# Mamba-style layer with a gated FFN: the first two output tiles of a batch leave VectorE for ScalarE and GpSimd

## The chip, the cores and the metric

One core of one Trainium2 chip runs the whole program in one launch. The metric is the device time in microseconds, the median of the timed runs. The instructions work on five queues: TensorE (PE, with its weight loads PEld), VectorE (DVE), ScalarE (ACT), GpSimd (POOL) and SyncE (SP), which here issues every DMA. The engines meet only at semaphores: `wait_ge` on one, `then_inc` on the other.

## The reference

Eight batches of 512 tokens with 512 features (u) pass two blocks in float32:

```python
zxbcdt = u @ in_proj_w.T
xBC = silu(causal_conv(xBC, 4 taps) + conv_b)
dt = softplus(dt_raw + dt_bias)
y = chunked_scan(x, dt, A, B, C) + x * D
yg = y * silu(z)
yn = yg * rsqrt(mean(yg * yg) + 1e-5) * norm_weight
x = layernorm(u + yn @ out_proj_w.T)
h = silu(x @ w_gate.T) * (x @ w_up.T)
x = layernorm(x + rmsnorm(h @ w_down.T))
```

The scan goes through chunks of 64 tokens. The weights of the second block are FP4 words with a scale for each group of 128. The change touches one line of this, the first layernorm: with r = rsqrt(mean square) of a token, it needs o * r + u (o is a row of the output projection), then mean and variance of that row, then (value - mean) / sqrt(variance + 1e-5).

## The kernel before, in words

The program has two phases. The first, up to about 1,390 us of the profiled span, treats the batches one after the other. `body(st)` is written once for each engine, and walks through 32 slots (`SLOTS`, numbered n): chunk c = n // 4 of the scan, group g = n % 4 of the heads. In the slots of batch b each engine also does the input projection and convolution of batch b + 1, and the output projection of batch b. The program holds the body three times: for batch 0, in a loop for batches 1 to 6, and for the last batch, which has nothing to project. The second phase is the FFN, which the change leaves as it is.

The order of each engine's queue is written out by hand. The table `BODY_USES` says in which slot TensorE fills one of the two PSUM banks `ps_in`: `q0` to `q2` are the sums of squares of the tokens of an output tile, `o0` to `o2` the output projections of 128 tokens each (16 matmuls, L794), `x0` to `x7` the projections that the convolution takes. o0 stands in slot 14, o1 in slot 22, o2 in slot 30, and q3, o3 in the tail behind the slots. The two banks alternate: a tile's bank must be emptied before the next but one is filled, and the semaphore `in_free` tells it.

What runs on each engine in a slot, as far as it matters here:
- DVE: at g = 0 `y_all` (L1396, adds the chunk's products in PSUM to y); `mixing` (L1360, decay times gb, 128x512, both in SBUF), for slot n + 2; at g = 0 `add_state` (L1375, twice); at g = 2 `y_before` (L1386, L1390); `use_in(st, n - 1)`, which takes what TensorE filled one slot before: `taps` (L1271, three taps of the convolution from PSUM) or `norm_tile` (L1418 to L1423) of an output tile; then `norm_tile_end` (L1428) of the tile of slot n - 2; then parts of softplus and cumulative sums (`dt_second`, L1288 to L1312; `dt_third`, L1320 to L1324) or of the FP4 decoding (`decode`, L1337 to L1352).
- POOL: `to_end` (L1660), `gate` (L1684), `decay_state` (L1666), `skip_term` (L1674), `sum_squares` (L1692 to L1694), and small powers of 128x1: `root` (L1702, r of a token) and `ln_root` (L1706, 1 / sqrt of the variance).
- ACT: `exp_group` (L1077), `aux` (L1059, L1064), `square` (L1071), and `take_conv` (L1016), which empties a convolution bank.
- SP: `store_x1` stores a finished tile from `res` (L567), `load_res` (L562) loads the residual into one of its two halves. They stand in the slot of o0 and o1, so SP stands there until the tile is normalised.

```python
v.scalar_tensor_tensor(res[:, i, :], ps_in[bk][:, :], rinv[:, tt:tt + 1], res[:, i, :],
                       ALU.mult, ALU.add).then_inc(in_free[bk], 1)
v.tensor_scalar(res[:, i, :], res[:, i, :], mv[:, i, 0:1], rstd[:, i:i + 1],
                ALU.subtract, ALU.mult).then_inc(x1_done, 1)
```

The first is L1418, in `norm_tile`, the second L1428, in `norm_tile_end`. Between them lie `bn_stats` (L1421), `bn_aggr` (L1422), the small sum (L1423), and `ln_root` on POOL.

Of the kernel before, what the change touches and what calls it, by code (L numbers as in the profile page):

```python
# [29 lines left out]
P = 128  # L30
# [44 lines left out]
TAIL = {"pro": ["x7", "z0"] + HEAD, "body": ["x7", "z0", "o3", "q3"] + HEAD, "last": ["o3", "q3"]}  # L75
AUX_ORDER = (0, 2, 1)
# [117 lines left out]
def build(nc, u_t, u_tok, w_in_t, conv_w, conv_b, dt_bias, a_log, d_skip, norm_w, w_out_t,  # L194
# [3 lines left out]
    with ctx:  # L198
# [88 lines left out]
        rstd = sb("rstd", [P, 2])  # L287
        wmax = sb("wmax", [P, 2 * KT])
# [8 lines left out]
        fw_lo = sb("fw_lo", [P, 2, DEC], F16)  # L297
        p1.close()
# [117 lines left out]
        rstd_done = sem("rstd_done")  # L416
        x1_done = sem("x1_done")
# [66 lines left out]
        def _(sp):  # L484
# [171 lines left out]
            def body(st):  # L656
# [5 lines left out]
                for n in range(SLOTS):  # L662
# [18 lines left out]
                    for tt in range(2):  # L681
                        if f"o{tt}" in st.at(n):
                            store_x1(b, tt)
                            load_res(b, tt + 2)
# [288 lines left out]
        def _(act):  # L973
# [74 lines left out]

            def aux(b, c, at):
# [29 lines left out]
            def body(st):  # L1079
                b = st.scan  # L1080
                for n in range(SLOTS):
# [9 lines left out]
                    use_in(st, n)  # L1091
                    if st.proj is not None and n == 7:
                        exp_dt(st.proj)
# [137 lines left out]
        def _(dve):  # L1231
# [175 lines left out]

            def norm_tile(st, tt):
# [4 lines left out]
                ch = Chain(dve, ln_chain, 12, b)  # L1413
                ch.k = 3 * tt
# [6 lines left out]
                ch.step(v.bn_stats(bn[:, i, :], res[:, i, :]), settled)  # L1421
                ch.step(v.bn_aggr(mv[:, i, :], bn[:, i, :]))  # L1422
                v.tensor_scalar(mv[:, i, 1:2], mv[:, i, 1:2], 1e-5, None, ALU.add).then_inc(ln_chain, 1)  # L1423
# [7 lines left out]
            def use_in(st, slot):  # L1431
                for name in st.at(slot):
                    if name in CONV_TILES:
                        taps(st, name)
                    elif name[0] == "q":
                        mean_square(st, int(name[1]))
                    elif name[0] == "o":
                        if int(name[1]) == TT - 1:
                            mean_square(st, TT - 1)
                        norm_tile(st, int(name[1]))  # L1440
# [7 lines left out]
            def body(st):  # L1448
# [3 lines left out]
                for n in range(SLOTS):  # L1452
# [16 lines left out]
                    for tt in range(TT - 2):  # L1469
                        if f"o{tt}" in st.at(n - 2):  # L1470
                            norm_tile_end(st, tt)
# [31 lines left out]
            v.memset(half[:, :], -0.5)  # L1503
            dve.wait_ge(w_xb_in, KT * 16)
# [138 lines left out]
        def _(pool):  # L1643
# [63 lines left out]

            def body(st):
                b = st.scan
                skip_term(b, 0)  # L1710
                for n in range(SLOTS):
# [13 lines left out]
                    for tt in range(TT):  # L1725
                        if n > 0 and f"q{tt}" in st.at(n - 1):
                            root(st, tt)
                        if n > 0 and f"o{tt}" in st.at(n - 1):
                            ln_root(b, tt)
                gate(st, NC - 1)  # L1730
# [133 lines left out]
```

## Time and profile before

| what | us |
|---|---|
| median of 3 runs | 1950.24 |
| lowest, highest | 1948.11, 1953.44 |
| the profiled execution's own time | 1956.19 |
| its span, first to last instruction | 1954.3 |
| PE busy | 1720.0 |
| DVE busy | 1419.7 |
| POOL busy | 1002.5 |
| ACT busy | 938.2 |

Busy times are sums over the whole span, and phases with different limits lie in them. A wait is put down to what ended last before it. In a timeline two numbers stand ahead of each instruction, its start and how long it took; an instruction of DVE or POOL whose row overlaps the next one's was still finishing. The time of an instruction includes what it waited for inside the engine.

### The profile page before, as it was taken

The numbers are of one execution on the slowest core, as the hardware profiler recorded it, in microseconds if no ns is written. First come the engines' busy times: TensorE is split into PE (matmuls) and PEld (weight loads), VectorE is DVE, ScalarE is ACT, GpSimd is POOL, SyncE is SP. The second block draws the span as 40 slices with busy tenths as digits, with TensorE's granted clock in tenths as the row PEclk, the third lists the DMA queues.
The fourth block names the chain that finished last, engine by engine and source line by source line (L and its number), as shares of the span: only waits on it lengthen the run. The fifth ranks groups of instructions, "written<-read, shape, count | busy, mean of one in ns | idle before, by whom it ended". The sixth has DMA issues, their size and how long they took to land.

```text
span 1954.3 us, 37182 instructions
## 1 busy us (share of the span) xinstructions
PE 1720.0 (88%) x11168; PEld 886.9 (45%) x11168; DVE 1419.7 (73%) x2295; ACT 938.2 (48%) x1647; POOL 1002.5 (51%) x1031
## 2 busy tenths in 40 slices
PE   2688889798888888988888897988799999999998
PEld 1244445445444454554454454455344444444443
DVE  6758757858766876686776688597677777777775
ACT  2463253344335426343533533442576666666662
POOL 0045436525444543552554365276577676777774
PEclk9898998898898888888889888987899999999999
DMA  6110140122014013112301401363011111011111
GB/s 208 48 47 26 41 98 19 39 61 73 24 41 110 26 35 79 39 38 49 90 25 41 98 26 41 70 186 54 33 33 55 33 55 45 33 54 54 33 34 54
DMA packets 214679, 109.66 MB, mean 56 GB/s; under 512 B 133796, under 2 KB 185696, under 8 KB 214496
## 3 DMA queue, kind: packets, MB, share of 16 engines
q1 hardware_dynamic: 214496, 107.37, 20.7%
q8 instruction: 97, 1.59, 0.4%
q14 instruction: 86, 0.70, 0.1%
HBM read 80.57 MB, written 26.76 MB: 55 GB/s over the span
## 4 chain that ended last, share of the span: by engine, by line
PE 56%; DVE 25%; issue 9%; SPq 4%; DMA 2%; ACT 2%; DVEq 1%; POOL 0%; ACTq 0%; POOLq 0%
PE ps_in L794 12%; PE ps_in L926 7%; PE ps_in L772 7%; PE ps_yo L941 6%; PE ps_yd L941 6%; PE ps_yo L852 5%; DVE pre L1271 5%; PE ps_s L926 4%; PE ps_t L926 4%; DVE mix L1360 4%; DVE state L1375 2%; PE ps_t L819 1%; SPq L543 1%; DVE res L1428 1%; PE ps_d L830 1%
## 5 line engine op out<-in xcount | busy, mean ns | idle before, releaser
L1077 ACT ACTIVATE decay<-ps_d 128x512 f32<-128x512 f32 x256 | 151.8, 593 | 333.2 <-PE ps_d L830 267.8
L772 PE MATMUL ps_in<-u_hi,w_hi 128*128 128x512 f16 (+1 forms) x608 | 238.0, 391 | 55.7 <-DVE u_lo L1258 34.1
L1360 DVE TENSOR_TENSOR mix<-decay,gb 128x512 f32<-128x512 f32 x256 | 227.1, 892 | 63.0 <-PE ps_yd L842 30.3
L1660 POOL TENSOR_TENSOR xend<-xpad,decay 128x256 f32<-128x256 f32 x256 | 180.7, 726 | 160.0 <-PE ps_yo L865 132.4
L794 PE MATMUL ps_in<-w_out,zg 128*128 128x512 f32 x512 | 253.0, 651 | 6.1 <-DVE pre L1271 6.1
L772 PE MATMUL ps_in<-u_lo,w_hi 128*128 128x512 f16 (+1 forms) x608 | 237.4, 390 | 0.0
L772 PE MATMUL ps_in<-u_hi,w_lo 128*128 128x512 f16 (+1 forms) x608 | 236.7, 389 | 0.0
L1752 POOL TENSOR_TENSOR gate_sum<-gate_sum,gate_part 128x512 f32<-128x512 f32 x88 | 142.2, 1616 | 104.6 <-DVE gate_part L1581 104.2
L1271 DVE SCALAR_TENSOR_TENSOR pre<-ps_in,cws,pre 128x511 f32<-128x511 f32 (+2 forms) x240 | 178.9, 746 | 8.6 <-ACT pre L1016 2.8
L794 PEld LDWEIGHTS ps_in<-w_out,zg 128*128 128x128 f32 x512 | 107.6, 217 | 133.3 <-issue 124.5
L852 PE MATMUL ps_yo<-bc,state 128*128 128x64 f32 x896 | 152.2, 341 | 16.9 <-DVE state L1375 16.8
L1016 ACT ACTIVATE pre<-ps_in,cb,cws 128x512 f32<-128x512 f32 x80 | 62.2, 778 | 207.2 <-PE ps_in L772 207.1
L852 PEld LDWEIGHTS ps_yo<-bc,state 128*128 128x128 f32 x896 | 143.3, 251 | 25.7 <-DVE state L1375 22.7
L842 PE MATMUL ps_yd<-mix,xpad 128*32 128x64 f32 x4096 | 99.8, 248 | 61.5 <-DVE y L1396 60.3
L926 PE MATMUL ps_in<-xt_hi,gu_w 128*128 128x512 f16 x352 | 134.7, 383 | 6.8 <-DVE gate_sum L1581 2.5
L926 PE MATMUL ps_in<-xt_lo,gu_w 128*128 128x512 f16 x352 | 134.5, 382 | 0.0
L842 PEld LDWEIGHTS ps_yd<-mix,xpad 128*32 128x32 f32 x4096 | 76.4, 126 | 111.3 <-issue 104.5
L830 PE MATMUL ps_d<-rhs_d,lhs_d 94*128 94x512 bf16 x256 | 109.2, 427 | 15.9 <-DMA lhs_d<-ld_dram 15.3
L772 PEld LDWEIGHTS ps_in<-u_hi,w_hi 128*128 128x128 f16 (+1 forms) x608 | 61.9, 102 | 134.1 <-issue 52.3
L1684 POOL TENSOR_TENSOR zg<-y,zg 128x512 f32<-128x512 f32 x64 | 93.2, 1456 | 55.3 <-DVE y L1396 54.7
L1752 POOL TENSOR_TENSOR up_sum<-up_sum,up_part 128x512 f32<-128x512 f32 x88 | 113.0, 1284 | 14.7 <-DVE up_part L1581 14.1
L1418 DVE SCALAR_TENSOR_TENSOR res<-ps_in,rinv,res 128x512 f32<-128x512 f32 x32 | 24.0, 751 | 118.8 <-PE ps_in L794 112.9
(182 smaller groups left out, 3844.3 us busy)
## 6 DMA issues: line engine op xcount, KB each, us to landing
ebc<-e_dram SPq DMA_DIRECT2D x256, 64.0 KB, 2.6
u<-u_t SPq DMA_DIRECT2D x9, 1024.0 KB, 5.2
res<-u_tok SPq DMA_DIRECT2D x32, 256.0 KB, 2.7
x_dram<-res SPq DMA_DIRECT2D x32, 256.0 KB, 2.0
xa<-x_dram SPq DMA_DIRECT2D x8, 1024.0 KB, 5.7
xr<-x_dram SPq DMA_DIRECT2D x32, 256.0 KB, 2.6
out<-xr SPq DMA_DIRECT2D x32, 256.0 KB, 2.0
fw_words<-gu_words SPq DMA_DIRECT2D x32, 176.0 KB, 3.0
```

Of the source, the lines that this page charges most:

```text
L772: last = mm(ps_in[bk][0:m, :], w[:, k, col:col + m], u[:, k, :], start=(k == 0 and j == 0), stop=(k == KT - 1 and j == 2))
L794: last = mm(ps_in[bk][:, :], zg[:, k, tt * P:(tt + 1) * P], w_out[:, k, :], start=(k == 0), stop=(k == CT - 1))
L830: mm(ps_d[n % 2][:, :].rearrange("p (k t) -> p k t", k=CT), lhs_d[0:94, c % 2, g, :], rhs_d[0:94, c % 2, g * CT:(g + 1) * CT, :], start=Tr ...
L842: last = mm(ps_yd[strip * 32:(strip + 1) * 32, tile * CH:(tile + 1) * CH], xpad[:, c % 2, g * CT + e, :], mix[:, g, e, :], start=True, sto ...
L852: last = mm(ps_yo[:, k * CH:(k + 1) * CH], state[:, k * P:(k + 1) * P], bc[:, 1, c * CH:(c + 1) * CH], start=True, stop=True)
L926: last = mm(ps_gu[u % len(ps_gu)][:, :], gu_w[:, g, col:col + P], x[p.par][:, g, :], start=(j == 0), stop=(j == 1))
L941: last = mm(ps_n[tt % 2][:, :], h[par][:, k, tt * P:(tt + 1) * P], w[:, k, :], start=(step == 0), stop=(step == TILE_MMS - 1))
L1077: ac(decay[:, n % NG, :, :].rearrange("p a b -> p (a b)"), ps_d[n % 2][:, :], ACT.Exp).then_inc(e_done, 1)
L1271: ins = v.scalar_tensor_tensor(pre[:, m, d:L], ps_in[bk][:, 0:L - d], cws[:, m, k:k + 1], pre[:, m, d:L], ALU.mult, ALU.add)
L1360: v.tensor_tensor(mix[:, n % NG, :, :], decay[:, n % NG, :, :], gb[:, c % 2, 0:CH].unsqueeze(1).broadcast_to([P, CT, CH]), ALU.mult).then_ ...
L1660: g_.tensor_tensor(xend[:, pairs, :], xpad[:, c % 2, pairs, :], decay[:, g, :, CH - 1:CH].broadcast_to([P, CT, 2 * HD]), ALU.mult).then_in ...
L1752: g_.tensor_tensor(to[:, buf, :], to[:, buf, :], part[:, buf, :], ALU.add).then_inc(part_done, 1)
```

## The change

The tiles o0 and o1 of every batch take another way. ACT takes the bank with the factor r into a new tile `out_t` (one slot after the projection's), POOL adds the residual (two after), DVE keeps `bn_stats`, `bn_aggr` and the small sum (three after), POOL makes 1 / sqrt of the variance and the negative mean times it, in two more small operations (four after), ACT normalises with scale and bias (five after), and SP stores the tile and loads the next residual (six after). Tiles 2 and 3 stay as they were. Slots are counted by six constants.

```diff
+OUT_TAKE, OUT_ADD, OUT_STATS, OUT_ROOT, OUT_END, OUT_STORE = 1, 2, 3, 4, 5, 6
...
                     for tt in range(2):
-                        if f"o{tt}" in st.at(n):
+                        if f"o{tt}" in st.at(n - OUT_STORE):
                             store_x1(b, tt)
                             load_res(b, tt + 2)
...
+            def take_out(st, tt):
+
+                b = st.scan
+                bk, _, full = st.bank(f"o{tt}")
+                act.wait_ge(in_full[bk], full)
+                act.wait_ge(rinv_done, b * TT + tt + 1)
+                need(act, out_added, b * 2 + tt)
+                ac(out_t[:, :], ps_in[bk][:, :], ACT.Identity, scale=rinv[:, tt:tt + 1]).then_inc(in_free[bk], 1)
+
+            def norm_out(b, tt):
+                act.wait_ge(nmean_done, (b * 2 + tt + 1) * 2)
+                ac(res[:, tt, :], res[:, tt, :], ACT.Identity, bias=nmean[:, tt:tt + 1], scale=rstd[:, tt:tt + 1])\
+                    .then_inc(x1_done, 1)
...
                     use_in(st, n)
+                    for tt in range(2):
+                        if f"o{tt}" in st.at(n - OUT_TAKE):
+                            take_out(st, tt)
+                        if f"o{tt}" in st.at(n - OUT_END):
+                            norm_out(b, tt)
...
-                        norm_tile(st, int(name[1]))
+                        if int(name[1]) >= 2:
+                            norm_tile(st, int(name[1]))
...
-                    for tt in range(TT - 2):
-                        if f"o{tt}" in st.at(n - 2):
-                            norm_tile_end(st, tt)
+                    for tt in range(2):
+                        if f"o{tt}" in st.at(n - OUT_STATS):
+                            dve.wait_ge(out_added, b * 2 + tt + 1)
+                            out_stats(b, tt)
...
+            def add_out(st, tt):
+                b = st.scan
+                bk, _, full = st.bank(f"o{tt}")
+                pool.wait_ge(in_free[bk], full)
+                pool.wait_ge(res_in[tt], b * 32 + 16)
+                g_.tensor_tensor(res[:, tt, :], res[:, tt, :], out_t[:, :], ALU.add).then_inc(out_added, 1)
+
+            def neg_mean(b, tt):
+                pool.wait_ge(ln_chain, b * 12 + 3 * tt + 3)
+                g_.tensor_tensor(nmean[:, tt:tt + 1], mv[:, tt, 0:1], minus[:, :], ALU.mult).then_inc(nmean_done, 1)
+                pool.wait_ge(rstd_done, b * TT + tt + 1)
+                pool.wait_ge(nmean_done, (b * 2 + tt) * 2 + 1)
+                g_.tensor_tensor(nmean[:, tt:tt + 1], nmean[:, tt:tt + 1], rstd[:, tt:tt + 1], ALU.mult).then_inc(nmean_done, 1)
...
-                        if n > 0 and f"o{tt}" in st.at(n - 1):
+                        if tt == 2 and f"o{tt}" in st.at(n - 1):
                             ln_root(b, tt)
+                        if tt < 2 and f"o{tt}" in st.at(n - OUT_ADD):
+                            add_out(st, tt)
+                        if tt < 2 and f"o{tt}" in st.at(n - OUT_ROOT):
+                            ln_root(b, tt)
+                            neg_mean(b, tt)
```

`out_stats` holds the three statistics instructions that `norm_tile` had, and `norm_tile` calls it for tiles 2 and 3.

How this moves the queues, at tile 0 of a batch. On POOL, slots 15 to 19; xend is `to_end`, zg `gate`, y `skip_term`. Before:

```order
38 L1693 TENSOR_TENSOR sq<-sq 128x128
39 L1694 TENSOR_TENSOR ssum<-sq 128x64
40 L1706 TENSOR_TENSOR rstd<-mv,half 128x1
41 L1660 TENSOR_TENSOR xend<-xpad,decay 128x256 x3
42 L1684 TENSOR_TENSOR zg<-y,zg 128x8x64
43 L1666 TENSOR_TENSOR state_d<-state,dec 128x1024
44 L1660 TENSOR_TENSOR xend<-xpad,decay 128x256
45 L1674 TENSOR_TENSOR y<-xs,dskip 128x512
46 L1692 TENSOR_TENSOR sq<-sq 128x256
```

And in the changed program:

```order
40 L1692 TENSOR_TENSOR xend<-xpad,decay 128x256 x2
41 L1745 TENSOR_TENSOR res<-res,out_t 128x512
42 L1692 TENSOR_TENSOR xend<-xpad,decay 128x256
43 L1716 TENSOR_TENSOR zg<-y,zg 128x8x64
44 L1698 TENSOR_TENSOR state_d<-state,dec 128x1024
45 L1692 TENSOR_TENSOR xend<-xpad,decay 128x256
46 L1706 TENSOR_TENSOR y<-xs,dskip 128x512
47 L1738 TENSOR_TENSOR rstd<-mv,half 128x1
48 L1749 TENSOR_TENSOR nmean<-mv,minus 128x1
49 L1752 TENSOR_TENSOR nmean<-nmean,rstd 128x1
50 L1724 TENSOR_TENSOR sq<-sq 128x256
```

The small power has left its place ahead of the three xend, the add stands between the second and the third of them, ahead of zg and state_d, and three small operations stand ahead of the sums of squares.

On DVE, slots 16 to 18, before:

```order
155 L1375 TENSOR_TENSOR state<-ps_yo,state_d 128x32x16
156 L1271 SCALAR_TENSOR_TENSOR pre<-ps_in,cws,pre 128x511
157 L1271 SCALAR_TENSOR_TENSOR pre<-ps_in,cws,pre 128x510
158 L1271 SCALAR_TENSOR_TENSOR pre<-ps_in,cws,pre 128x509
159 L1428 TENSOR_SCALAR res<-res,mv,rstd 128x512
160 L1360 TENSOR_TENSOR mix<-decay,gb 128x512
161 L1299 SCALAR_TENSOR_TENSOR dtd<-dtd,dtb 128x256
162 L1300 SCALAR_TENSOR_TENSOR dtd<-dta,dtd 128x256
```

And now:

```order
155 L1296 SCALAR_TENSOR_TENSOR pre<-ps_in,cws,pre 128x509
156 L1385 TENSOR_TENSOR mix<-decay,gb 128x512
157 L1437 BN_STATS bn<-res 128x6
158 L1438 BN_AGGR mv<-bn 128x2
159 L1439 TENSOR_SCALAR mv<-mv 128x1
160 L1324 SCALAR_TENSOR_TENSOR dtd<-dtd,dtb 128x256
161 L1325 SCALAR_TENSOR_TENSOR dtd<-dta,dtd 128x256
```

The normalising TENSOR_SCALAR ahead of mix is gone, and the statistics, which stood ahead of y_all in slot 15, now stand between mix and the dt chain.

## Rows read from the trace of the kernel before

**Rows 1.** The page: the chain that ended last, shares by engine.
```profile
PE 56%; DVE 25%; issue 9%; SPq 4%; DMA 2%; ACT 2%; DVEq 1%; POOL 0%; ACTq 0%; POOLq 0%
```
**Rows 2.** Windows of batch 3: us, busy us of PE, PEld, DVE, ACT, POOL.
```profile
663.70:682.70 19.00, 13.92 (x162) 8.20 (x161) 18.12 (x28) 10.23 (x19) 12.68 (x14) 0.91 0.22 62
682.70:700.90 18.20, 18.20 (x92) 10.29 (x92) 13.09 (x24) 5.26 (x12) 7.44 (x9) 0.81 0.00 0
700.90:718.20 17.30, 12.42 (x153) 7.27 (x152) 16.99 (x25) 5.67 (x12) 13.05 (x14) 0.96 0.19 53
```
**Rows 3.** Timeline of PE: within and from_before behind tile 0's stretch.
```profile
680.98 1.08 PE L842 MATMUL ps_yd<-mix,xpad 128*32 128x64 f32 x32 [2.49 <-DVE y L1396]
682.69 3.67 PE L852 MATMUL ps_yo<-bc,state 128*128 128x64 f32 x16 [0.62 <-DVE state L1375]
```
**Rows 4.** Timeline of DVE, slots 16 to 20 of batch 3.
```profile
667.20 1.78 DVE L1428 TENSOR_SCALAR res<-res,mv,rstd 128x512 f32<-128x512 f32 x1
668.91 1.11 DVE L1360 TENSOR_TENSOR mix<-decay,gb 128x512 f32<-128x512 f32 x1
669.94 1.26 DVE L1299 SCALAR_TENSOR_TENSOR dtd<-dtd,dtb 128x256 f32<-128x256 f32 x1
...
673.02 0.69 DVE L1360 TENSOR_TENSOR mix<-decay,gb 128x512 f32<-128x512 f32 x1 [0.30 <-DVE dtb L1303]
...
677.18 0.78 DVE L1360 TENSOR_TENSOR mix<-decay,gb 128x512 f32<-128x512 f32 x1
...
680.15 0.68 DVE L1396 TENSOR_TENSOR y<-ps_yd,y 128x512 f32<-128x512 f32 x1
```
**Rows 5.** Timeline of POOL, the same slots.
```profile
663.70 1.81 POOL L1660 TENSOR_TENSOR xend<-xpad,decay 128x256 f32<-128x256 f32 x3 [2.49 <-PE ps_yo L865]
665.46 1.27 POOL L1684 TENSOR_TENSOR zg<-y,zg 128x512 f32<-128x512 f32 x1
666.69 2.01 POOL L1666 TENSOR_TENSOR state_d<-state,dec 128x1024 f32<-128x1024 f32 x1
668.66 0.81 POOL L1660 TENSOR_TENSOR xend<-xpad,decay 128x256 f32<-128x256 f32 x1
669.43 1.49 POOL L1674 TENSOR_TENSOR y<-xs,dskip 128x512 f32<-128x512 f32 x1
```
**Rows 6.** Timeline of DVE around tile 1, slots 23 to 28.
```profile
695.71 0.75 DVE L1418 SCALAR_TENSOR_TENSOR res<-ps_in,rinv,res 128x512 f32<-128x512 f32 x1 [4.21 <-PE ps_in L794]
696.49 0.69 DVE L1421 BATCH_NORM_STATS2 bn<-res 128x6 f32<-128x512 f32 x1
...
697.65 0.42 DVE L1320 TENSOR_TENSOR dtc<-dtc,dte 128x256 f32<-128x256 f32 x1
...
699.69 0.69 DVE L1396 TENSOR_TENSOR y<-ps_yd,y 128x512 f32<-128x512 f32 x1
...
704.34 1.79 DVE L1428 TENSOR_SCALAR res<-res,mv,rstd 128x512 f32<-128x512 f32 x1
706.05 1.11 DVE L1360 TENSOR_TENSOR mix<-decay,gb 128x512 f32<-128x512 f32 x1
...
715.71 0.69 DVE L1396 TENSOR_TENSOR y<-ps_yd,y 128x512 f32<-128x512 f32 x1
```
**Rows 7.** The last batch, DVE.
```profile
1309.56 0.75 DVE L1418 SCALAR_TENSOR_TENSOR res<-ps_in,rinv,res 128x512 f32<-128x512 f32 x1 [0.28 <-PE ps_in L794]
```
**Rows 8.** Groups by line: count, busy us, mean ns of one, idle before.
```profile
L1186 ACT ACTIVATE gate_part<-ps_in,gs 128x512 f32<-128x512 f32 x88 | 60.4, 687 | 22.2 <-PE ps_in L926 22.1
...
L1752 POOL TENSOR_TENSOR up_sum<-up_sum,up_part 128x512 f32<-128x512 f32 x88 | 113.0, 1284 | 14.7 <-DVE up_part L1581 14.1
```
**Rows 9.** A small POOL power, and a DVE operation that starts under it.
```profile
685.60 0.65 POOL L1702 TENSOR_TENSOR rinv<-msv,half 128x1 f32<-128x1 f32 x1 [0.89 <-DVE msv L1406]
...
685.87 0.34 DVE L1340 TENSOR_SCALAR fw_mag<-fw_words 128x352 int32<-128x352 int32 x1
```
**Rows 10.** The SP queue in slot 29.
```profile
721.57 0.35 SPq L582 DMA_DIRECT2D fw_words<-gu_words  x1
```

More of the change, by code:

```diff
@@ L287, in build @@
         rstd = sb("rstd", [P, 2])
+        minus = sb("minus", [P, 1])
+        nmean = sb("nmean", [P, 2])
         wmax = sb("wmax", [P, 2 * KT])
@@ L297, in build @@
         fw_lo = sb("fw_lo", [P, 2, DEC], F16)
+        out_t = sb("out_t", [P, DM])
         p1.close()
@@ L416, in build @@
         rstd_done = sem("rstd_done")
+        out_added = sem("out_added")
+        nmean_done = sem("nmean_done")
         x1_done = sem("x1_done")
@@ L1406, in mean_square, with out_stats @@
                 v.tensor_scalar(msv[:, tt:tt + 1], src[:, 0:1], 1.0 / DI, 1e-5, ALU.mult, ALU.add).then_inc(free, 1)
+            def out_stats(b, tt):
+                i = tt % 2
+                ch = Chain(dve, ln_chain, 12, b)
+                ch.k = 3 * tt
+                ch.step(v.bn_stats(bn[:, i, :], res[:, i, :]), settled)
+                ch.step(v.bn_aggr(mv[:, i, :], bn[:, i, :]))
+                v.tensor_scalar(mv[:, i, 1:2], mv[:, i, 1:2], 1e-5, None, ALU.add).then_inc(ln_chain, 1)
             def norm_tile(st, tt):
@@ L1412, in norm_tile @@
                 i = tt % 2
-                ch = Chain(dve, ln_chain, 12, b)
-                ch.k = 3 * tt
                 dve.wait_ge(in_full[bk], full)
@@ L1420, in norm_tile @@
                 dve.wait_ge(in_free[bk], full)
-                ch.step(v.bn_stats(bn[:, i, :], res[:, i, :]), settled)
-                ch.step(v.bn_aggr(mv[:, i, :], bn[:, i, :]))
-                v.tensor_scalar(mv[:, i, 1:2], mv[:, i, 1:2], 1e-5, None, ALU.add).then_inc(ln_chain, 1)
+                out_stats(b, tt)
             def norm_tile_end(st, tt):
@@ L1468, in body @@
                         use_in(st, n - 1)
-                    for tt in range(TT - 2):
-                        if f"o{tt}" in st.at(n - 2):
-                            norm_tile_end(st, tt)
+                    for tt in range(2):
+                        if f"o{tt}" in st.at(n - OUT_STATS):
+                            dve.wait_ge(out_added, b * 2 + tt + 1)
+                            out_stats(b, tt)
                     if st.proj is not None:
@@ L1503, in _ @@
             v.memset(half[:, :], -0.5)
+            v.memset(minus[:, :], -1.0)
             dve.wait_ge(w_xb_in, KT * 16)
```

## The prediction

> **What bounds the kernel now.** I read the shares of the chain first: PE 56%, DVE 25%, and POOL and ACT next to nothing [rows 1]. The two are limits in turn, so the place of an edit decides. The windows of one batch show it [rows 2]: where TensorE runs an output projection (682.70 to 700.90) it is busy for 18.20 of 18.20 us and DVE for 13.09; in the stretch ahead of it, 663.70 to 682.70, DVE is busy for 18.12 of 19.00 and POOL for 12.68, and the like from 700.90 to 718.20 (16.99 and 13.05 of 17.30). TensorE waits there: 2.49 us for DVE's y_all, then for its state [rows 3]. So in slots 16 to 20 and 24 to 28 every microsecond of DVE moves the batch. All that the change moves lies in or beside these two stretches, once per tile and batch.
>
> The timelines of DVE and POOL are to be laid beside each other [rows 4, 5]. POOL's state_d runs 666.69 to 668.70. DVE's normalising operation asks at 667.20 and ends at 668.98, 0.28 behind it. The mix asks at 668.91; POOL's xend ends at 669.47, the mix at 670.02, 0.55 later. The dtd asks at 669.94; POOL's y ends at 670.92, the dtd at 671.20, again 0.28 later. Alone a mix takes 0.69, and an operation of 256 elements 0.42 [rows 4, 6]. So a DVE operation that reads and writes SBUF waits out a running POOL operation, then the next POOL operation waits for it: they take turns, and the time of the two adds up. Taps and state, which read PSUM, do not wait.
>
> A page of the Trainium skill says the same of the port pair that the two engines share (SBUF — State Buffer, Who interferes with whom): DVE operations with two SBUF inputs, or in a mode with two ports, and GpSimd operations lock each other out for the whole instruction. It speaks against moving an add to GpSimd.
>
> **The change part by part, tile 0 of a batch.**
>
> *Leaves slot 15:* res from the bank, 0.75 (tile 1's, [rows 6]), and the statistics. DVE stood idle ahead of it and TensorE's products end only later, so this gives almost nothing. At tile 1 DVE idles 4.21 us for the bank; its y_all then comes at 699.69 where TensorE's next product keeps the state from being much earlier. I credit 0.1.
>
> *Leaves slot 16:* the normalising operation, 1.78 at 667.20 and 1.79 at 704.34 [rows 4, 6], on the path.
>
> *Comes to slot 17, on the path:* the statistics: 0.69 for bn_stats, with aggregation, small sum and their waits 1.16 (696.49 to the next operation at 697.65, [rows 6]). They read one SBUF operand; nothing in slots 15 and 23 shows them under POOL, so between 1.16 and, behind a state_d of 2.0, 3.2; I take 1.16, the one that is shown.
>
> *Comes to POOL:* an add of 128x512 in SBUF, 1.28 by the same form [rows 8], between the second and third xend. Its data are there: ACT takes the bank behind its convolution tile, at about 662.7. Then three small operations, 0.55 each at the least, 0.65 in the row of one under DVE [rows 9]. Before, one of the three stood in an idle stretch.
>
> Now the walk, with the turns above. POOL: xend, xend from 663.70, 0.60 each, to 664.9; add to 666.2; xend to 666.8; gate, 1.27, to 668.1 [rows 5]. DVE asks for its mix at 667.2, as it did for the normalising operation, and gets it at 668.1, to 668.65. Then state_d, 2.0, to 670.55, and under it the statistics to 669.75. dtd asks there, ends at 670.85: **0.35 earlier** than before (671.20). So 1.78 went, 1.16 came, and the gate's collision cost the rest. But POOL is 1.9 us later than it was, with the xend, y (1.04) and small ones still ahead: the next dtd waits for xend, to 671.65, the one after for y, and the mix of 673.02 asks at 673.35: **0.35 later**. y of L1390 then waits for the first sum of squares, 0.6; after the taps, which are free, POOL is at its xends until 678.25, and the mix that asked at 677.18 ends at 678.85 in place of 677.96. y_all comes at about 681.05 in place of 680.15: **+0.9**.
>
> *Tile 1, the same way.* Taps to 704.35; add to 703.35, xend to 703.95, gate to 705.2; mix to 705.8 (before: normalising to 706.13, mix to 707.16); statistics to 706.9 under state_d, which runs to 707.7; the decoding's operation behind it to 707.9, which is 0.4 earlier; then mix behind xend +0.1, y behind y +0.3, and in slots 26 to 28 the sums of squares and xends, moved by add and small ones, stand before four decoding operations each: y_all at 716.4 in place of 715.71: **+0.7**.
>
> *The small operations.* I let them block nobody: at 685.87 a DVE operation runs its 0.34 under one of 0.65 [rows 9]. By the skill's rule (same page and section) each would hold the pair for its whole instruction; the row differs, so the row is taken.
>
> *ACT* gets 0.69 [rows 8] in slots 15 and 23 and about as much in 19 and 27, where it is busy for 10.23 of 19.00 us [rows 2]: one exponential and one copy come 0.7 later, which nobody waits for at once. Cost 0, between -0.1 and 0.3 per tile if TensorE's transposes feel it. If ACT had to wait for nmean behind POOL, exponents for two slots later would be next; they have several us.
>
> *SP* no longer stands in slots 14 and 22. The partial sums leave up to 12 us earlier, but the rows for the next batch wait for the decoding of slot 29 (its load goes at 721.57, [rows 10]), as before. The store of tile 1 now stands in slot 28, with its tile ready near 712. Cost 0; without these 9 us of cover the next batch's rows would be late.
>
> **The sum.** 0.9 + 0.7 - 0.1 = 1.5 us per batch, times 7 = 10.5. In the last batch the bank's operation is on the path (idle ahead of it only 0.28, [rows 7]), and there is no convolution; moving 1.96 us out of slot 15 gives part of it, up to TensorE's state product; I take -1. Together **+9.5 us**. The profiled execution took 1956.19 for a span of 1954.3, so it would be 1965.7; the median of the runs is 5.95 lower, which gives 1959.7, say **1960**. A measurement of this kernel tells some 0.3%, 5.9 us, from no change.
>
> **The rivals.**
>
> *Faster: the new collisions do not come.* If the add is quite hidden under the taps and POOL's delay meets no more DVE operations than its old order did, each tile saves 1.78 - 1.16 = 0.6, sixteen times 10 us: 1940. For it: POOL idles for a third of the stretch. Against: DVE idles for less than 1 us of it, so any later POOL operation meets one. The far end, with statistics hidden as well, would be 16 x 1.78 = 28 us, 1922; they stand in the middle of the busy stretch, so I give it next to nothing.
>
> *No change:* the two effects cancel, -5.9 to +5.9, if only half of the later collisions come: 1950.
>
> *Slower by much: POOL becomes the bound.* If the small operations block too, 3 x 0.55 less what the path already waits, about 1 us per tile, the sum is 9.5 + 16 = 25 us: 1976. It decides where a small operation starts ahead of a DVE operation of two SBUF operands and that one's row grows beyond 0.69. This is the skill's rule above, and its other page (Perfetto Trace Analysis, Optimizing Scalar/DVE Operations) says in the same sense that offloading between those two engines might not help.
>
> *The change does not do what it says:* a late bank. ACT takes o0 behind x1, up to 1.5 us after DVE could; the next user of the bank comes in slot 17, at 664.2, so it has the time. Price 0, and no chance of its own.
>
> **How the numbers follow.** The forecast (1956 to 1970) 0.48, faster 0.22, no change 0.20, much slower 0.10. Faster by over 0.3%: 0.22; within: 0.20; slower: 0.58. Forecast and no change alone are 0.68; the range must reach most of faster and part of much slower: 1940 to 1975.
>
> **What would show it.** DVE's busy time falls by the 32 removed operations' sum less longer mixes; POOL's rises by 16 x (1.28 + 1.1), about 38 us. The mixes behind the taps of tile 0 should take 1.4 us. From 663.7 in batch 3, y_all of slot 20 should come 17.4 us after the first state operation rather than 16.4; if it comes in 16 or less, the collisions are wrong. Mixes that stay at their old length, or statistics of 0.69 with idle around them, would make the forecast fall; statistics above 1 us under state_d would put it higher. A row of SP in slot 30 later than DVE's slot 29 would show a queue that I costed at nothing.

## The result, and the profile after

The changed kernel takes **1963.97 us** (median of four runs, 1960.95 to 1965.73), the kernel before in the same measurement 1949.66 (1948.11 to 1953.44): **1.0069** of it, 95% interval 1.005 to 1.0088. The profiled execution took 1965.73 for a span of 1963.9. That is slower, and the total was forecast within 4 us; but the runs below show that it is the sum of other terms than those predicted. The two profiled executions lie 9.5 us apart and the medians 14.3, because the kernel before was profiled in an execution 6.5 us above its median and the changed one 1.8 above; what follows accounts for the 9.5, not for the rest.

The page of the changed kernel (busy times, and the chain that ended last):

```profile
PE 1707.3 (87%) x11168; PEld 881.6 (45%) x11168; DVE 1393.8 (71%) x2264; ACT 955.9 (49%) x1679; POOL 1041.3 (53%) x1079
...
PE 61%; DVE 22%; issue 9%; ACT 3%; SPq 2%; DMA 2%; DVEq 1%; POOL 1%; ACTq 0%; POOLq 0%
```

The change does what it says: VectorE's busy time falls by 25.9 us (1419.7 before), GpSimd's rises by 38.8 (1002.5 before; 38 was forecast). DVE's share of the chain falls from 25% to 22%; ACT's goes from 2% to 3% and POOL's from 0% to 1% [rows 1].

To see where the time went, each batch was cut at the same operations of VectorE, by its timeline: the first state operation of a chunk (S) and the output addition y_all (Y). Us per batch, before and after; batches 1 to 6 run in the loop:

| stretch | holds | before | after | sum over 8 batches |
|---|---|---|---|---|
| S of slot 4 to S of slot 16 | first chunks | 50.1 to 54.6 in batches 0 to 6 | 49.9 to 52.2 | -8.2 |
| S of slot 16 to Y of slot 20 | tile 0 | 16.38 to 16.41 in the loop | 16.86 to 16.88 | +3.6 (last batch +0.9 of it) |
| S of slot 24 to Y of slot 28 | tile 1 | 14.79 to 14.80 in the loop | 14.46 to 14.47 in the loop | -1.7 |
| last Y to the next S | end of a batch, loop's back edge | 43.7 to 44.0 | batches 1 to 5: 45.9 to 47.3; 0 and 6: 43.8, 43.9 | +12.3 |
| Y of slot 28 to the last Y, last batch | | 16.69 | 20.73 | +4.0 |
| the rest, prologue included | | | | -0.1 |

Sum +9.9 us by the last addition of the last batch (1370.2 before, 1380.1 after). The windows of batch 3, the same stretches as in [rows 2]:

```profile
668.50:687.50 19.00, 13.87 (x161) 8.19 (x160) 17.97 (x29) 10.37 (x20) 15.54 (x18) 0.91 0.22 62
687.50:705.90 18.40, 17.96 (x92) 10.15 (x92) 11.93 (x21) 6.17 (x13) 7.01 (x9) 0.81 0.08 18
705.90:722.90 17.00, 12.35 (x153) 7.17 (x152) 16.43 (x26) 6.35 (x13) 16.07 (x18) 0.96 0.19 54
```

The fifth busy time, POOL's, is the one that moves: 12.68 to 15.54 us of 19.00, and 13.05 of 17.30 to 16.07 of 17.00. In the third stretch GpSimd idles for less than 1 us.

**Tile 0.** VectorE's timeline in slots 16 to 20 of batch 3, to lay beside [rows 4]:

```profile
668.53 0.69 DVE L1400 TENSOR_TENSOR state<-ps_s,state_d 128x512 f32<-128x512 f32 x1 [0.65 <-PE ps_yo L871]
...
671.96 1.32 DVE L1385 TENSOR_TENSOR mix<-decay,gb 128x512 f32<-128x512 f32 x1
673.21 0.68 DVE L1437 BATCH_NORM_STATS2 bn<-res 128x6 f32<-128x512 f32 x1
...
674.33 1.10 DVE L1324 SCALAR_TENSOR_TENSOR dtd<-dtd,dtb 128x256 f32<-128x256 f32 x1
...
677.94 0.69 DVE L1385 TENSOR_TENSOR mix<-decay,gb 128x512 f32<-128x512 f32 x1 [0.30 <-DVE dtb L1328]
...
679.27 0.69 DVE L1415 TENSOR_TENSOR y<-y,yoff 128x512 f32<-128x512 f32 x1
...
682.10 0.68 DVE L1385 TENSOR_TENSOR mix<-decay,gb 128x512 f32<-128x512 f32 x1
682.70 1.12 DVE L1332 TENSOR_TENSOR_SCAN dte<-mask,dtb 128x256 f32<-128x256 bf16 x1
...
685.40 0.68 DVE L1421 TENSOR_TENSOR y<-ps_yd,y 128x512 f32<-128x512 f32 x1
```

and GpSimd's, beside [rows 5]:

```profile
669.64 1.27 POOL L1745 TENSOR_TENSOR res<-res,out_t 128x512 f32<-128x512 f32 x1
...
672.68 2.47 POOL L1698 TENSOR_TENSOR state_d<-state,dec 128x1024 f32<-128x1024 f32 x1
...
677.07 0.61 POOL L1738 TENSOR_TENSOR rstd<-mv,half 128x1 f32<-128x1 f32 x1
677.64 0.19 POOL L1749 TENSOR_TENSOR nmean<-mv,minus 128x1 f32<-128x1 f32 x1
677.90 0.19 POOL L1752 TENSOR_TENSOR nmean<-nmean,rstd 128x1 f32<-128x1 f32 x1
678.04 1.18 POOL L1724 TENSOR_TENSOR sq<-sq 128x256 f32<-128x256 f32 x1
679.30 0.98 POOL L1725 TENSOR_TENSOR sq<-sq 128x128 f32<-128x128 f32 x1
```

The mix behind the taps takes 1.32 us, held by the gate. State_d, which asks while that mix still runs, takes 2.47 us instead of 2.01 [rows 5], and the statistics, 1.12 us from 673.21 to the next operation at 674.33, run beside it. Up to there the forecast walk holds. Later it doesn't. The mix at 677.94 starts beside the second nmean operation and runs its plain 0.69 us; the first sum of squares, which asks at 678.04, is the one that waits (1.18 us). It has ended, at 679.22, when the y of L1415 asks at 679.27 and runs its plain 0.69; the second sum waits for that y in turn (0.98).

**The loop's end.** This is where most of the time comes from. ScalarE's timeline at the end of batch 3, before and after:

```profile
765.21 0.69 ACT L1040 ACTIVATE zg<-ps_in,uundo 128x512 f32<-128x512 f32 x1 [1.90 <-PE ps_in L772]
765.91 1.28 ACT L1077 ACT_TABLE_LOAD   x1
```

```profile
769.99 0.69 ACT L1046 ACTIVATE zg<-ps_in,uundo 128x512 f32<-128x512 f32 x1 [1.90 <-PE ps_in L778]
774.11 1.28 ACT L1097 ACT_TABLE_LOAD   x1 [3.43 <-DVE mix L1385]
```

The table load follows the last z tile at once before; after, 3.43 us pass. The releaser that the row names (a mix) had long been done. The trace also holds the branch that closes the loop, under the z tile: before, the next record of ScalarE's own follows it after 0.21 to 0.23 us in all five passes, in the changed kernel after 3.06 to 3.85. The first exponentials and the xpad of the next batch are late by as much, and TensorE waits for that xpad. The waits of TensorE over the window 776 to 831, before and after, show it, and what pays a part back:

```profile
PE ps_d L830 <- DMA lhs_d<-ld_dram: 2.9, 1, 2.9
```

```profile
PE ps_t L827 <- ACT xpad L1079: 5.9, 1, 5.9
```

Before, TensorE waits 2.9 us for the lhs_d load in the first chunks of that batch; after, it comes late enough to find it there. From 120 to 1400 us its waits for lhs_d fall from 15.3 to 5.6 us, and those for xpad rise from 15.6 to 32.6. The stall adds 12.3 us and 8.2 come back in the stretch of the lhs_d loads. That stretch scatters: it sums to 397.4 to 404.9 us in the eight traces of this study without the stall and to 394.2 to 397.1 in the five with it. The two stretches together average 708.7 us without and 715.7 with it, so the net price of the stall is nearer 7 us than the 4 of this one pair.

A thing that no computation explains changed too, the queue that brings instructions (packets, MB, share), before and after:

```profile
q14 instruction: 86, 0.70, 0.1%
```

```profile
q14 instruction: 110, 0.89, 0.2%
```

24 packets of 8 KB more. The stall shows behind batches 1 to 5 only, where the loop branches back; between batch 0 and 1, and 6 and 7, where no branch is taken backwards, it doesn't. That gave the theory: the cause is where ScalarE's loop lies among its instructions, and nothing that it computes.

**The last batch.** Its work on TensorE between chunks is shorter (no projection of a next batch), and the chain that ended last goes through GpSimd, in order of time (start, us, what):

```profile
1351.34 0.58 POOL xend L1692
1351.93 1.72 POOL res L1745
...
1358.92 1.45 POOL y L1706
1360.37 0.96 POOL rstd L1738
...
1361.82 0.69 POOL sq L1724
...
1363.48 0.59 PE ps_in L792 x2
```

Before, the same place of the chain goes through VectorE:

```profile
1354.09 0.73 DVE mix L1360
...
1355.35 0.69 DVE state L1375
...
1356.08 3.68 PE ps_yo L852 x16
```

### The profile page after: what moved, and what is told of

Its sections match the earlier page's. It is cut to its first block, busy times and chain, and to the rows that moved or that the text cites. A ratio compares the mean times of both kernels' runs of the same rounds, so it can differ in the third digit from the quotient of the medians.

```text
span 1963.9 us, 37287 instructions
## 1 busy us (share of the span) xinstructions
PE 1707.3 (87%) x11168; PEld 881.6 (45%) x11168; DVE 1393.8 (71%) x2264; ACT 955.9 (49%) x1679; POOL 1041.3 (53%) x1079
## 4 chain that ended last, share of the span: by engine, by line
PE 61%; DVE 22%; issue 9%; ACT 3%; SPq 2%; DMA 2%; DVEq 1%; POOL 1%; ACTq 0%; POOLq 0%
PE ps_in L800 13%; PE ps_in L778 10%; PE ps_in L932 7%; PE ps_yo L947 6%; PE ps_yd L947 6%; PE ps_yo L858 5%; DVE pre L1296 5%; PE ps_s L932 4%; DVE mix L1385 4%; PE ps_t L932 4%; DVE state L1400 2%; PE ps_t L825 2%; PE ps_d L836 2%; PE ps_s L871 1%; PE ps_yd L848 1%
## 5 line engine op out<-in xcount | busy, mean ns | idle before, releaser
L858 PE MATMUL ps_yo<-bc,state 128*128 128x64 f32 x896 | 152.2, 341 | 15.3 <-DVE state L1400 15.3
L1421 DVE TENSOR_TENSOR y<-ps_yd,y 128x512 f32<-128x512 f32 x64 | 44.1, 689 | 107.2 <-PE ps_yd L848 106.7
```

The lines of the kernel that those rows point to most:

```text
L858: last = mm(ps_yo[:, k * CH:(k + 1) * CH], state[:, k * P:(k + 1) * P], bc[:, 1, c * CH:(c + 1) * CH], start=True, stop=True)
```

## Experiments

Places below are places in ScalarE's (or GpSimd's) list of instructions in the compiled program; ScalarE's records up to the branch are two fewer in every trace, so the traces give the same places. The branch at the end of ScalarE's batch loop stands at 564 in the kernel before and at 580 after; the loop begins at 271 and 277.

### The stall: place or work?

The kernel before with waits on a semaphore that is long met (the program packs two in an instruction):

```diff
             ac(aneg[:, :], aneg[:, :], ACT.Exp).then_inc(pro_act, 1)
+            for _ in range(32):
+                act.wait_ge(small_in, N_SMALL)
             act.wait_ge(pro_dve, W_SCALED)
```

> The kernel before with 32 waits that are long met (16 instructions of ScalarE, two waits in each) in ScalarE's idle time before its first weight block; nothing of the change is in it. Its instruction list then has the branch at the end of the batch loop at place 580 instead of 564, as the changed kernel has. Theory A (the changed kernel's stall of about 3.4 us on ScalarE behind the loop's back edge comes from where the loop lies in the instruction list, not from what the change computes): the same stall shows in batches 1 to 5, the stretch from the last output addition of a batch to the next state operation grows from 43.9 to about 46.5 us, and part of it is given back by the wait for the lhs_d load; 1952 to 1957 us in all, about 4 above the kernel before. Theory B (the stall comes from the moved work, such as the normalisation that ScalarE does late): no stall, 43.9 us in that stretch, 1950 us.

The stall is there, in a kernel without any of the change: at the end of batch 3

```profile
774.05 1.28 ACT L1077 ACT_TABLE_LOAD   x1 [2.81 <-issue]
```

```profile
q14 instruction: 110, 0.90, 0.2%
```

The last stretch of batches 1 to 5 takes 47.5, 45.9, 46.1, 46.3, 46.4 us instead of 43.7 to 44.0. Median 1960.21 us, the kernel before 1954.42 on that chip; ratio 1.0019, interval 0.9996 to 1.0042. Theory A holds for the stall. In the total it shows as 3.7 us by the ratio and 5.8 by the medians, and the interval includes no change at all.

The other way round, the changed kernel with 476 such waits, so that the loop ends at 818 (50 behind 768, as 564 is 52 behind 512):

> The changed kernel with 476 waits that are long met (238 instructions of ScalarE, some 12 us of its idle time in the prologue), so that its batch loop begins at place 515 of ScalarE's instructions and ends at 818 instead of 277 to 580. Theory A (the place of the loop makes the stall): a loop that begins close behind a multiple of 256 places and ends 50 behind another is like the one of the kernel before, so the stall goes and the stretch from the last output addition to the next state operation is 44 to 44.5 us in all batches; 1960 us, 3 to 5 less than the changed kernel (less what the prologue loses, at most 2). Theory B (the moved work makes it): 46 to 47 us there, 1964 us.

The stall is gone; end of batch 3:

```profile
775.35 0.69 ACT L1046 ACTIVATE zg<-ps_in,uundo 128x512 f32<-128x512 f32 x1 [1.90 <-PE ps_in L778]
776.06 1.28 ACT L1097 ACT_TABLE_LOAD   x1
```

```profile
q14 instruction: 87, 0.71, 0.1%
```

43.9 to 44.0 us in that stretch in the whole loop. The total doesn't show it, 1964.8 us (1.0057, interval 1.0033 to 1.008), for the waits cost more than I had allowed. Their line in the trace sums them up (durations in ns, first and last start in us):

```profile
L1163 ACTq EVENT_SEMAPHORE  x237: 38/38/38, 13.4 to 32.1; - x119
```

With the time between them that is 0.08 us for each instruction, and the first state operation of batch 0 comes at 127.43 instead of 122.03. The forecast of at most 2 us lost in the prologue was wrong; 5.4 were.

### Where the border lies

The kernel before with 20 and with 26 waits, loop's end at 574 and 577:

> The kernel before with 20 long met waits (10 instructions) on ScalarE in the prologue; its loop ends at place 574, between 570, where there was no stall, and 580, where there was one. If the border is 64 places behind a multiple of 256 (576), no stall and 86 packets in the instruction queue; if it lies nearer to 570, the stall and about 110 packets.

> The kernel before with 26 long met waits (13 instructions) on ScalarE in the prologue: its loop ends at place 577, one behind 576 = 512 + 64. If the border is 576, the stall of about 3.4 us behind the back edge shows in batches 1 to 5 and the instruction queue has about 110 packets; if the border is between 577 and 580, no stall and 86 packets.

At 574 there is no stall, 85 packets, and 1950.47 us in the one execution; the last stretch of batches 1 to 5 is 43.7 to 44.4 us. At 577 the whole stall is there, end of batch 3:

```profile
772.07 0.69 ACT L1040 ACTIVATE zg<-ps_in,uundo 128x512 f32<-128x512 f32 x1 [1.90 <-PE ps_in L772]
776.93 1.28 ACT L1077 ACT_TABLE_LOAD   x1 [4.17 <-issue]
```

```profile
q14 instruction: 111, 0.90, 0.1%
```

and the one execution took 1964.7 us. Three instructions that do nothing are the only difference of the two; some of the 14 us between two single executions, on two chips, is their scatter. The border is between 574 and 577, as the guess of 576 has it. It is the loop's end that counts: a loop that begins at 277 stalls (the changed kernel), one that begins at 281 doesn't (this one with 20 waits).

The traces tell more than that guess. In the changed kernel with 476 waits the waits follow each other with 0.04 us between them, but with 0.35 us between places 64 and 65 and 0.32 between 192 and 193. The run with both costs taken out, below, with its waits elsewhere in time, has the same two pauses at the same two places (at 5.35 and 17.7 us there, at 17.9 and 28.0 here). So ScalarE's instructions come in pieces with borders at 64 and 192, and 576 = 64 + 4 x 128 lies in the same series. That the series goes on so between 192 and 576 is inferred.

The Trainium skill (Runtime: NRT & Kernel Launch, Instruction fetch mechanics) says that an engine holds two blocks of 256 instructions, fetches ahead in order, and that a taken branch out of the two costs a fetch. The runs agree in kind. Whether they agree in size hangs on where the first block begins, which the list doesn't tell. With blocks counted from the first instruction, the loop from 277 to 580 lies in two of them and would be free, which it isn't. With borders at 64, 320, 576 and 832 it lies in three, the loops from 271 to 564, 281 to 574 and 515 to 818 lie in two, and all thirteen traces agree with the rule. The pauses at 64 and 192 speak for the second reading. A loop that begins behind 320 and ends behind 576 would settle it; none was run.

VectorE's own batch loop, of 465 to 475 records a pass, has 2.7 to 3.2 us behind each of its taken branches in every run, the kernel before included, so that is no part of the difference. GpSimd's branch is followed by its next record after 0.08 us in both kernels.

### The last batch

The changed kernel with the old path where `st.kind == "last"`, in all engines:

```diff
+MOVED = (0, 1)
+def moved(st, tt):
+    return tt in MOVED and st.kind != "last"
...
-                        if int(name[1]) >= 2:
+                        if not moved(st, int(name[1])):
                             norm_tile(st, int(name[1]))
```

> The changed kernel with the last batch left on the old path (VectorE takes the bank, adds, and normalises). Theory A (GpSimd becomes the bound of the last batch, and that is 4 to 5 us of the loss): the last batch is back at 12.65 us to the y_all of tile 4 and 16.7 us in its last chunk, 1959 to 1960 us. Theory B (the last batch is no worse off with the new path, its later end only follows from the earlier batches): 1963 to 1964 us.

1957.87 us, ratio 1.000 (interval 0.9974 to 1.0026). In the last batch tile 0's stretch is 12.66 us (13.54 with the change, 12.65 before), and from Y of slot 28 to the last one 16.45 (20.73; 16.69 before). Theory A: by the stretches 5 us of the loss are here. The ratio falls by more, from 1.0069 to 1.000, but the two were measured on different chips, and their intervals allow 5 us.

### Both costs taken out

That kernel with ScalarE's loop moved to 515 to 818, by 280 waits that are met at once ahead of its first load and 196 behind it, all in idle time:

```diff
+            for _ in range(280):
+                act.wait_ge(small_in, 0)
             act.wait_ge(small_in, N_SMALL)

             ac(aneg[:, :], aneg[:, :], ACT.Exp).then_inc(pro_act, 1)
+            for _ in range(196):
+                act.wait_ge(small_in, N_SMALL)
```

> The changed kernel with both costs that the runs have named taken out and nothing else: the last batch on the old path, and ScalarE's batch loop at places 515 to 818, moved there by 238 instructions of met waits that stand in its idle times of the prologue (the first 12 us, and before the first weight block). Theory A (these two are the whole loss; what tile 0 loses in a batch, 0.48 us, and tile 1 wins, 0.33, nearly cancel): 43.9 us from the last output addition to the next state operation, the prologue within 1 us, and a time within 2 us of the kernel before, 0.999 to 1.002 of it. Theory B (something else costs too, hidden so far by the stall): over 1.003 of it.

1948.85 us (1943.26 to 1951.57) against 1951.28: **0.9983, interval 0.9972 to 0.9995**. The prologue is as before (first state operation at 122.23), the last stretch 43.7 to 44.0 us. So the loop's end and the last batch are the whole loss, and in batches 0 to 6 the change itself costs nothing: tile 0's +0.48 and tile 1's -0.33 us are still there. The ratio lies just below theory A's range; a gain of 0.17% over the kernel before is at the edge of what the runs can tell.

### What the addition costs

The changed kernel with GpSimd's addition cut to one column, which leaves the residual out of all other columns of these tiles:

```diff
-                g_.tensor_tensor(res[:, tt, :], res[:, tt, :], out_t[:, :], ALU.add).then_inc(out_added, 1)
+                g_.tensor_tensor(res[:, tt, 0:1], res[:, tt, 0:1], out_t[:, 0:1], ALU.add).then_inc(out_added, 1)
```

> The changed kernel with GpSimd's addition of the residual cut to one column (the residual is left out of the output tiles 0 and 1 but for that column). All else, the semaphores too, is as in the changed kernel. Theory A (the addition holds GpSimd and VectorE in turn, 1.3 us each time, and that is what made tile 0's stretch 0.5 us longer than before): the stretch from the state operations of slot 16 to the output addition of slot 20 falls from 16.87 to 15.6 to 16.2 us, that of tile 1 from 14.47 to 13.5 to 14.2, and the last batch gains 1 to 1.7 us; about 1950 to 1956 us, with the 3.4 us stall at the loop's end still there. Theory B (the two stretches are bound by VectorE's own list and by state_d, not by the addition): both within 0.2 us of the changed kernel, 1962 to 1964 us.

Neither theory. 1961.15 us (1.004, interval 1.0023 to 1.0056). Tile 0's stretch falls only to 16.48 us, and tile 1's *rises* from 14.47 to 14.80. The reason is in the slot behind the taps; VectorE and GpSimd in batch 3:

```profile
671.06 2.19 DVE L1385 TENSOR_TENSOR mix<-decay,gb 128x512 f32<-128x512 f32 x1
```

```profile
670.69 2.02 POOL L1698 TENSOR_TENSOR state_d<-state,dec 128x1024 f32<-128x1024 f32 x1
```

Without the addition the gate and state_d come 1.1 us earlier, and the mix that asks at 671.06 has to wait for all of state_d: 2.19 us instead of 1.32. In the changed kernel the addition lies beside the taps, which read PSUM and don't wait, and puts state_d behind that mix. The addition still costs tile 0 0.39 us (16.87 to 16.48) by what it delays later. The four operations of the dt chain behind the statistics take 0.72, 0.42, 0.29 and 0.84 us here and 1.10, 0.73, 1.02 and 0.35 with it, which makes up for the longer mix, and the scan's 1.12 us above is 0.68 here.

The last batch gains more than either theory said: tile 0's stretch falls from 13.54 to 12.53 us, tile 1's from 8.82 to 7.73, and the last one from 20.73 to 19.16. GpSimd is on its chain even so; in the last chunk the addition is 1.6 of the 4.0 us.

Tile 1's gain is the same kind of thing. The changed kernel, VectorE and GpSimd in slots 24 to 28 of batch 3:

```profile
705.96 0.69 DVE L1400 TENSOR_TENSOR state<-ps_s,state_d 128x512 f32<-128x512 f32 x1 [0.60 <-PE ps_yo L871]
...
709.39 1.32 DVE L1385 TENSOR_TENSOR mix<-decay,gb 128x512 f32<-128x512 f32 x1
...
717.41 0.68 DVE L1385 TENSOR_TENSOR mix<-decay,gb 128x512 f32<-128x512 f32 x1
718.00 0.46 DVE L1362 TENSOR_SCALAR fw_words<-fw_words,shift 128x352 int32<-128x352 int32 x1
...
720.43 0.69 DVE L1421 TENSOR_TENSOR y<-ps_yd,y 128x512 f32<-128x512 f32 x1
```

```profile
718.59 2.29 POOL L1692 TENSOR_TENSOR xend<-xpad,decay 128x256 f32<-128x256 f32 x3 [0.33 <-POOL ssum L1726]
```

GpSimd is late with its sums, its three xends begin only at 718.59, and the mix at 717.41 and the first decoding operation run at 0.68 and 0.46 (1.03 and 0.76 in the kernel before). Without the addition, the same two:

```profile
716.45 0.85 DVE L1385 TENSOR_TENSOR mix<-decay,gb 128x512 f32<-128x512 f32 x1
717.23 0.76 DVE L1362 TENSOR_SCALAR fw_words<-fw_words,shift 128x352 int32<-128x352 int32 x1
```

### ScalarE normalises, nothing else moves

VectorE keeps the bank, the residual and the statistics in slots 15 and 23, GpSimd makes rstd and the two small products, ScalarE normalises two slots after the bank:

```diff
-                        if int(name[1]) >= 2:
-                            norm_tile(st, int(name[1]))
+                        norm_tile(st, int(name[1]))
...
+                        if n > 0 and f"o{tt}" in st.at(n - 1):
+                            ln_root(b, tt)
+                            if tt < 2:
+                                neg_mean(b, tt)
```

> VectorE keeps taking the bank, the residual and the statistics as in the kernel before; GpSimd makes rstd and minus mean times rstd (three operations on one column), and ScalarE only normalises. Nothing of 128x512 is added on GpSimd. Theory A (GpSimd's addition is what eats the gain, small operations hardly hold VectorE): the operation of 1.8 us leaves VectorE in slots 17 and 25 and nothing takes its place, so both stretches of a batch get 0.5 to 1.2 us shorter; 1938 to 1948 us where the loop's end, at place 570 of ScalarE's list, makes no stall, up to 5 us more where it does. Theory B (VectorE is not what bounds those stretches, or the small operations on GpSimd hold it as well): 1949 to 1953 us.

1953.09 us, ratio 0.9993 (interval 0.9972 to 1.0014). The total is theory B's; the stretches move as theory A has it, but by less than its 0.5 to 1.2 us. The two stretches are 16.10 and 14.55 us, 0.3 and 0.25 shorter than before, where an operation of 1.78 us had left each. The reason, in batch 3:

```profile
669.84 2.06 DVE L1383 TENSOR_TENSOR mix<-decay,gb 128x512 f32<-128x512 f32 x1
```

```profile
669.33 2.02 POOL L1691 TENSOR_TENSOR state_d<-state,dec 128x1024 f32<-128x1024 f32 x1
```

Before, the normalising operation waited out state_d, and the mix behind it took 1.11 [rows 4, 5]. Now the mix waits it out. Alone the normalising operation takes 0.54 us (its shortest in the kernel before); the rest of its 1.78 was the wait, and the wait is there without it.

With the last batch on the old path as well:

> ScalarE only normalises (as in the run before this one), and the last batch is left on the path of the kernel before. Theory A (only the last batch of that version lost, 1.1 us in its last chunk, the loop won 0.3 us in either stretch of a batch): 2 to 4 us below the kernel before, 0.998 to 0.999 of it. Theory B (what the two stretches win is taken back by the wait for lhs_d in the first chunks of the next batch): 1.000, within 0.1%.

1952.06 us against 1953.56, ratio 0.9985 (interval 0.9969 to 1.000). The last batch is back at 12.66 and 16.31 us. The total is within theory A's range, at the edge of what the runs can tell.

### Two more

Tile 1 alone moved, tile 0 and the last batch as before:

```diff
+MOVED = (1,)
+def moved(st, tt):
+    return tt in MOVED and st.kind != "last"
```

> The change for output tile 1 alone, tile 0 and the whole last batch on the old path; ScalarE's loop ends at place 572, where there is no stall. Theory A (tile 1's gain of 0.33 us a batch is its own): the stretch from the state operations of slot 24's chunk to the output addition 14.47 us, tile 0's 16.38 as before, no stall; 0 to 2.5 us below the kernel before. Theory B (tile 1 wins only what tile 0 has put off): 14.8 us in that stretch and no difference in all.

The stretches are as theory A has them, 16.38 and 14.47 us (14.94 in batch 1), no stall. The total isn't: 1952.86 us, ratio 1.0013 (interval 0.9998 to 1.0028), where 0 to 2.5 us below the kernel before were expected. The 2 us that the stretches win don't show in it. The stretch of the first chunks, with its wait for lhs_d, moves by 2 to 4 us from batch to batch and from execution to execution, so that gains of this size are below what can be told.

GpSimd shows 7.17 us of "issue" at the end of its loop in the kernel before. Was that the same stall? 192 met waits, so that its loop lies at 257 to 472:

```diff
             g_.partition_all_reduce(maxes_all[:, :], maxes[:, :], P, RMAX).then_inc(pro_pool, 1)
+            for _ in range(192):
+                pool.wait_ge(pro_dve, MAXES_READY)
```

> The kernel before with 192 long met waits (96 instructions) in GpSimd's idle time of the prologue, so that its batch loop lies at places 257 to 472 instead of 161 to 376 and crosses no multiple of 256. Theory A (what holds at the end of ScalarE's loop holds for GpSimd's: a loop that runs over 64 or more places into another block of 256 is fetched anew): the 7.2 us in which GpSimd issues nothing behind its last reduction go, its y and xend of the next batch are done 5 us earlier, the two mix operations of VectorE at the batch's start fall from 1.80 to 1.36 us; the time falls by 0 to 5 us, as PE's and VectorE's chains there hang little on it. Theory B (GpSimd's 7 us are a cost of its loop itself): nothing changes, 1950 to 1954 us.

No:

```profile
760.54 1.03 POOL L1674 TENSOR_TENSOR y<-xs,dskip 128x512 f32<-128x512 f32 x1 [7.02 <-issue]
```

1955.02 us, ratio 1.0005 (interval 0.9988 to 1.0022). These 7 us follow a reduction over the partitions, several us behind the loop's branch; whether they are the reduction's own, behind a recorded 0.38 us, was not tried.

## Why the prediction came out, and where it was wrong

The sign, the total (1960 forecast, 1963.97 measured) and the range were right. Only some of the steps were, and that the total fits is luck.

- **Tile 0, +0.9 per batch:** +0.48 measured. The walk holds up to the mix of slot 18: mix behind the taps 1.32 us for a walked 1.45, statistics 1.12 for 1.16. That mix is 0.16 us late (9.41 from the first state operation, 9.25 before), not 0.35. What failed is the second half: I priced each of the small operations at 0.55 and let them delay all that follows on GpSimd. The two products take 0.19, so y of L1415 is not held (0.6 in the walk), nor the mix behind the taps (0.68; walked to end 0.89 later). Only the scan is, by 0.44. For the stretch that I gave as the test, 17.4 us were forecast where it had been 16.4; it came out at 16.87, halfway.
- **Tile 1, +0.7 per batch:** -0.33, the wrong sign. The same later half: I had the late xends stand before each decoding operation; they are so late that the mix and the first of those operations pass ahead of them. The run without the addition confirms it from the other side, 14.80 us.
- **The sum, 1.5 times 7 = 10.5 us:** the moved work brings 0.48 - 0.33 = 0.15 us per batch. The run with both other costs taken out, 0.9983 of the kernel before, shows that it is nothing in total.
- **ScalarE, cost 0:** this step failed most. I counted what ScalarE has to do and whether it had the time, and it had. I did not count that ten more instructions in its loop and six ahead of it move the loop's end from 564 to 580, over a border at about 576. That is 12.3 us of stall in five batches, less what TensorE would have waited for lhs_d anyhow: 4 us net in the pair of traces, 7 as the mean of all. Shown by the same stall without the change, by its absence in the changed kernel with its loop elsewhere, and by the step from 574 to 577.
- **The last batch, -1 us:** +5.0. I read only VectorE's row [rows 7] and credited what leaves it. GpSimd's work between two chunks is the same there, while TensorE's is shorter; the addition and the small operations come on the path. In the rivals I had that mechanism (GpSimd becomes the bound) and priced it for all batches by small operations that block; it decides in the last batch only, by GpSimd's own length. Leaving that batch out gives it back.
- **SP, cost 0:** held. TensorE's waits for lhs_d are 14.3 us in the changed kernel with its loop moved, 15.3 before; in the changed kernel they fall to 5.6, and SPq's share of the chain from 4% to 2% [rows 1], because the stall brings TensorE there later.
- **The Trainium skill's rule on the shared ports** (SBUF — State Buffer, Who interferes with whom): for operations of 512 elements the trace agrees, in this kernel and each variant, the mix of 2.19 us beside a state_d of 2.02 most plainly. The two small products run in 0.19 us, and the mix that starts beside one of them keeps its plain 0.69, so the price of the rival of 1976, 0.55 us for each that blocks, had no ground. The row that I set against the rule [rows 9] holds an operation of VectorE with one SBUF input; for two it tested nothing.
- **The sum as a test:** the moved work of seven batches was forecast 10 us too high, the stall was missing (4 to 7 us), and the last batch was 6 too low. Errors of either sign add up to the forecast total within 4. A total that fits shows none of its terms.

## What to carry to other kernels

Before and after an edit inside a loop, count each engine's instructions from the program's start to the loop's back edge, and read the packets of the instruction queue: 24 more of them here are the sign of a loop that is fetched anew, and three idle instructions more or less made or removed it. The surest sign is the gap behind the taken branch itself. An operation that waits for the other engine of a shared port doesn't take the wait along when it goes: look for who stands next in that place. Of the 1.78 us that left here 0.54 were the operation's own, and 0.3 were won. Read the batch that has less beside it (the first, the last) on its own; an engine with reserve in the loop may bound the time there.

## What the runs showed of the hardware that I had not expected

- ScalarE's loop of 294 to 304 instructions has 0.2 us behind each taken branch when it ends at place 564, 570, 572, 574 or 818, and 3.0 to 4.3 us and about 24 more packets of 8 KB when it ends at 577 or 580.
- ScalarE pauses for 0.3 us between places 64 and 65, and 192 and 193, of its list, wherever in time they fall.
- A met wait is not free: 238 instructions of two waits each, at 0.08 us, held ScalarE so that its first weight block began at 32.30 us instead of 26.19.
- An addition on GpSimd can shorten a stretch of VectorE by putting other GpSimd operations behind VectorE's next ones: 14.80 us without it, 14.47 with it.
